# Attention weights staged in four pieces, query and key first, behind the identity alone

## The edit

The constants are loaded in two parts: the identity in front of the attention weights, with a semaphore of its own on which TensorE's warm-up waits, and the rest behind them. The attention weights are loaded and split in four pieces of 512 columns: query and key for kc 0 and 1 (pieces 0 and 1), value and output for kc 0 and 1 (pieces 2 and 3). The products of k and q wait for pieces 0 and 1 alone, those of v and of the output projection for 2 and 3. All other pieces are numbered two higher and keep their buffers; a piece that reuses a buffer waits for those that lay in it. ScalarE splits pieces 0 to 3 ahead of the two turns of batch 0; VectorE makes the low part of piece 0, GpSimd those of 1, 2 and 3. VectorE waits for the rest of the constants where it first uses them.

```diff
--- before.py
+++ after.py
@@ -75,21 +75,21 @@
         up.3.0 k_turn.1.2
         """,
     "ACT": """
-        piece.0.0 piece.1.0 turn.1.0 turn.0.0 piece.3.0 piece.2.0 k.0.0 q.0.0 k.1.0 piece.4.0 q_split.0.0
-        v.1.0 q.1.0 mask.1.0 piece.5.0 v.0.0 mask.3.0 ln1_apply.0.1 k_turn.0.0 mask.5.0 mask.7.0 k_turn.1.0
-        turn.0.1 turn.1.1 wide.0.0 q_split.1.0 piece.7.0 mask.9.0 mask.11.0 mask.15.0 mask.13.0 wide.1.0
-        k.0.1 q.0.1 piece.6.0 q_split.0.1 at.0.0 piece.8.0 mask.1.1 at.1.0 mask.3.1 q.1.1 k.1.1 wide.0.1
+        piece.0.0 piece.1.0 piece.2.0 piece.3.0 turn.1.0 turn.0.0 piece.5.0 piece.4.0 k.0.0 q.0.0 k.1.0 piece.6.0 q_split.0.0
+        v.1.0 q.1.0 mask.1.0 piece.7.0 v.0.0 mask.3.0 ln1_apply.0.1 k_turn.0.0 mask.5.0 mask.7.0 k_turn.1.0
+        turn.0.1 turn.1.1 wide.0.0 q_split.1.0 piece.9.0 mask.9.0 mask.11.0 mask.15.0 mask.13.0 wide.1.0
+        k.0.1 q.0.1 piece.8.0 q_split.0.1 at.0.0 piece.10.0 mask.1.1 at.1.0 mask.3.1 q.1.1 k.1.1 wide.0.1
         mask.5.1 k_turn.1.1 v.1.1 mask.7.1 k_turn.0.1 v.0.1 q_split.1.1 mask.11.1 turn.2.0 mask.9.1 turn.3.0
-        piece.9.0 ln1_apply.0.2 mask.15.1 gate.0.0 mask.13.1 gate.1.0 turn.0.2 turn.1.2 route.0.0 gate.2.0
+        piece.11.0 ln1_apply.0.2 mask.15.1 gate.0.0 mask.13.1 gate.1.0 turn.0.2 turn.1.2 route.0.0 gate.2.0
         k.0.2 q.0.2 wide.1.1 q_split.0.2 split.0.0 k_split.0.2 k.1.2 v.1.2 k_turn.0.2 at.0.1 at.1.1 v.0.2
         k_split.1.2 q.1.2 split.1.0 split.2.0 gate.3.0 gate.4.0 gate.5.0 k_turn.1.2 split.4.0 split.5.0
         split.3.0 wide.1.2 q_split.1.2
         """,
     "POOL": """
-        rstd1.0.0 piece.1.0 piece.2.0 rstd1.0.1 piece.3.0 piece.4.0 mask.1.0 piece.5.0 qk.0.0 mask.3.0
-        mask.7.0 mask.5.0 qk.1.0 piece.7.0 mask.11.0 mask.9.0 mask.15.0 mask.13.0 at.0.0 qk.0.1 at.1.0
-        mask.3.1 mask.1.1 piece.8.0 mask.5.1 rstd2.0.0 mask.7.1 qk.1.1 rstd1.0.2 piece.9.0 mask.15.1
-        mask.9.1 mask.13.1 mask.11.1 k_split.0.2 split.0.0 piece.6.0 weigh.1.0 qk.0.2 split.1.0 weigh.2.0
+        rstd1.0.0 piece.1.0 piece.2.0 piece.3.0 piece.4.0 rstd1.0.1 piece.5.0 piece.6.0 mask.1.0 piece.7.0 qk.0.0 mask.3.0
+        mask.7.0 mask.5.0 qk.1.0 piece.9.0 mask.11.0 mask.9.0 mask.15.0 mask.13.0 at.0.0 qk.0.1 at.1.0
+        mask.3.1 mask.1.1 piece.10.0 mask.5.1 rstd2.0.0 mask.7.1 qk.1.1 rstd1.0.2 piece.11.0 mask.15.1
+        mask.9.1 mask.13.1 mask.11.1 k_split.0.2 split.0.0 piece.8.0 weigh.1.0 qk.0.2 split.1.0 weigh.2.0
         qk.1.2 at.1.1 split.2.0 at.0.1 weigh.4.0 weigh.5.0 weigh.3.0 rstd2.0.1
         """,
     "DVE": """
@@ -105,8 +105,8 @@
         ln2_apply.0.1 blocks.1.1 mask.7.2 mask.6.2 ln1_stats.0.3 gate.8.0 q_split.1.2 gate.7.0
         """,
     "SP": """
-        load_x.0.0 consts.0.0 piece.0.0 piece.1.0 piece.3.0 piece.2.0 load_x.0.1 piece.5.0 piece.9.0
-        piece.4.0 piece.6.0 load_x.0.2 piece.7.0 small.0.0 piece.8.0 cw_store.0.0 cw_load.0.0 cw_load.1.0
+        load_x.0.0 consts.0.0 piece.0.0 piece.1.0 piece.2.0 piece.3.0 consts.1.0 piece.5.0 piece.4.0 load_x.0.1 piece.7.0 piece.11.0
+        piece.6.0 piece.8.0 load_x.0.2 piece.9.0 small.0.0 piece.10.0 cw_store.0.0 cw_load.0.0 cw_load.1.0
         cw_load.2.0 cw_load.4.0 load_x.0.3 cw_load.3.0
         """,
 }
@@ -337,7 +337,7 @@
         out_v = out.rearrange("b (s p) d -> b p s d", p=P)
 
 
-        cst_in, small_in, zeros_set = sem("cst_in"), sem("small_in"), sem("zeros_set")
+        ident_in, cst_in, small_in, zeros_set = sem("ident_in"), sem("cst_in"), sem("small_in"), sem("zeros_set")
         split_hi, SPLIT_HI = sem("split_hi"), nth("ACT", ("piece",))
         attn_split, SPLIT_DVE = sem("attn_split"), nth("DVE", ("piece",))
         split_lo, SPLIT_POOL = sem("split_lo"), nth("POOL", ("piece",))
@@ -487,10 +487,13 @@
 
 
         GU = 2 * KC * FF
-        staging = ([cw_all[:, 2 * j:2 * j + 2, :].rearrange("p a n -> p (a n)") for j in range(2)]
+        NA = 2 * KC
+        staging = ([cw_all[:, j, :] for j in range(NA)]
                    + [scores[:, 2 * j:2 * j + 2, :, :].rearrange("p a h n -> p (a h n)") for j in range(4)]
-                   + [x_mid[1 - j][:, :, :].rearrange("p s d -> p (s d)") for j in range(2)])
-        PIECES = [(w_qkvo[:, kc], 4 * D, wa_hi[:, kc], wa_lo[:, kc]) for kc in range(KC)]
+                   + [x_mid[1 - j][:, :, :].rearrange("p s d -> p (s d)") for j in range(2)]
+                   + [cw_all[:, 0:2, :].rearrange("p a n -> p (a n)"), cw_all[:, 2, :]])
+        PIECES = [(w_qkvo[:, kc, cs], 2 * D, wa_hi[:, kc, cs], wa_lo[:, kc, cs])
+                  for cs in (slice(0, 2 * D), slice(2 * D, 4 * D)) for kc in range(KC)]
         for s in range(0, SLOTS, 2):
             n = min(2, SLOTS - s)
             PIECES.append((w_gate_up[:, s * GU:(s + n) * GU], n * GU,
@@ -501,10 +504,10 @@
             PIECES.append((w_down[:, s * D:(s + n) * D], n * D,
                            wd_hi[:, s:s + n].rearrange("p s n -> p (s n)"),
                            wd_lo[:, s:s + n].rearrange("p s n -> p (s n)")))
-        NP, NS = len(PIECES), len(staging)
+        NP, NS = len(PIECES), len(staging) - 2
         staged = [sem(f"staged{n}") for n in range(NP)]
-        GATE_PIECE = [KC + i // 2 for i in range(SLOTS)]
-        DOWN_PIECE = [KC + (SLOTS + 1) // 2 + i // 4 for i in range(SLOTS)]
+        GATE_PIECE = [NA + i // 2 for i in range(SLOTS)]
+        DOWN_PIECE = [NA + (SLOTS + 1) // 2 + i // 4 for i in range(SLOTS)]
 
         def wait_split(eng, n):
 
@@ -531,15 +534,21 @@
                 if name == "load_x":
                     load_x(b)
                 elif name == "consts":
-                    sp.dma_start(cst[:, :], consts).then_inc(cst_in, 16)
+                    if i == 0:
+                        sp.dma_start(cst[:, 0:C_CAUSAL], consts[:, 0:C_CAUSAL]).then_inc(ident_in, 16)
+                    else:
+                        sp.dma_start(cst[:, C_CAUSAL:], consts[:, C_CAUSAL:]).then_inc(cst_in, 16)
                 elif name == "small":
                     sp.dma_start(bias_sb[:, :], bias.partition_broadcast(P)).then_inc(small_in, 16)
                     sp.dma_start(wr[:, :, :], w_router).then_inc(small_in, 16)
                 elif name == "piece":
-                    if i >= NS:
-                        wait_split(sp, i - NS)
+                    if i == NS:
+                        wait_split(sp, 0)
+                        wait_split(sp, 1)
+                    elif i > NS:
+                        wait_split(sp, 2)
                     src, cols, _, _ = PIECES[i]
-                    sp.dma_start(staging[i % NS][:, 0:cols], src).then_inc(staged[i], 16)
+                    sp.dma_start(staging[i][:, 0:cols], src).then_inc(staged[i], 16)
                 elif name == "cw_store":
                     sp.wait_ge(cw_turned, b + 1)
                     for g in range(SUBS):
@@ -591,7 +600,7 @@
             def weights_high(n):
                 _, cols, hi, _ = PIECES[n]
                 act.wait_ge(staged[n], 16)
-                nc.scalar.activation(hi, staging[n % NS][:, 0:cols], ACT.Copy).then_inc(split_hi, 1)
+                nc.scalar.activation(hi, staging[n][:, 0:cols], ACT.Copy).then_inc(split_hi, 1)
 
 
             act.wait_ge(zeros_set, 1)
@@ -678,7 +687,7 @@
                 elif name == "mask":
 
                     if b == 0:
-                        wait_split(act, KC + (i % SM) // 2)
+                        wait_split(act, NA + (i % SM) // 2)
                     act.wait_ge(filled, FILLED["scores", i, b])
                     wait_filled(act, "values", (i // 4 - 2) % 4, b if i >= 8 else b - 1)
                     nc.scalar.activation(scores[:, i % SM, :, :].rearrange("p h q -> p (h q)"),
@@ -725,7 +734,7 @@
                 if name == "piece":
                     pool.wait_ge(split_hi, SPLIT_HI["piece", i, 0])
                     _, cols, hi, lo = PIECES[i]
-                    nc.gpsimd.tensor_tensor(lo, staging[i % NS][:, 0:cols], hi.bitcast(f32), ALU.subtract)\
+                    nc.gpsimd.tensor_tensor(lo, staging[i][:, 0:cols], hi.bitcast(f32), ALU.subtract)\
                         .then_inc(split_lo, 1)
                 elif name == "rstd1":
                     pool.wait_ge(var1_ready, VAR1["ln1_stats", 0, b])
@@ -825,7 +834,6 @@
                         last = nc.vector.tensor_scalar(norm1[:, s, :], x_in[b % XB][:, s, :], rstd1[:, s:s + 1],
                                                        shift1[:, s:s + 1], ALU.mult, ALU.add)
                     last.then_inc(norm1_ready, 1)
-                    dve.wait_ge(cst_in, 16)
                 elif name == "turn":
                     dve.wait_ge(turn_hi, TURN_HI["turn", i, b])
                     dst, hi = (xa_lo, xa_hi) if i < 2 else (xt_lo[b % 2], xt_hi[b % 2])
@@ -876,6 +884,7 @@
                         last = nc.vector.transpose(blocks[:, j * n:(j + 1) * n], src[:, j, 0:n])
                     last.then_inc(blocked, 1)
                 elif name == "state":
+                    wait_for(dve, cst_in, 16)
```

(8 more changed lines are left out.)

## What the kernel has to compute

```python
x = L0_attn_x                                   # (16, 512, 256)
xn = layernorm(x)
q, k = elu(xn @ Wq.T) + 1, elu(xn @ Wk.T) + 1   # 16 heads of 16
v = xn @ Wv.T
# per head, over the tokens i in order:
#   kv_sum += k_i v_i^T ; k_sum += k_i ; out_i = (q_i kv_sum) / (q_i . k_sum + EPS)
x = x + out @ Wo.T
y = layernorm(x)
scores = sigmoid(y @ gate_w.T)                  # groups, then 4 of 8 experts, weights cw
x = x + sum_e cw[:, e] * ((silu(y @ Wg[e]) * (y @ Wu[e])) @ Wd[e]) + shared(y)
```

## Baseline

| | us |
|---|---|
| time, median of 3 runs | 1012.54 |
| the runs | 1011.27, 1012.54, 1014.08 |
| time of the profiled execution | 1011.97 |
| its span in the trace | 1010.2 |
| TensorE busy in the span | 986.5 (98%) |
| VectorE busy | 880.6 (87%) |
| GpSimd busy | 591.8 (59%) |
| ScalarE busy | 445.8 (44%) |

### Profiler output for the unedited kernel

One profiled execution on the slowest core, in us unless ns is written; L12 is line 12 of the kernel. 1 busy time (PEld: TensorE's weight loads), 2 busy tenths in 40 slices (PEclk: granted clock), 3 DMA queues, 4 the chain that ended last, 5 costly groups with the idle time before them and its releaser, 6 DMA issues.

```text
span 1010.2 us, 25366 instructions
## 1 busy us (share of the span) xinstructions
PE 986.5 (98%) x10037; PEld 847.7 (84%) x10037; DVE 880.6 (87%) x1832; ACT 445.8 (44%) x778; POOL 591.8 (59%) x468
## 2 busy tenths in 40 slices
PE   6899999999999999999999999999999999999998
PEld 5677888888888888888888888888888888888887
DVE  5998999898998989989898998989989898998564
ACT  6765343354544445343354543445453354432322
POOL 5765655657454674655647454675555647454654
PEclk9999999999999999999999999999999999999999
DMA  7002434445352453434335342453324434241421
GB/s 256 2 2 75 103 75 121 83 105 121 82 123 56 135 107 107 100 75 120 86 105 116 80 125 60 120 123 105 96 75 121 90 105 96 70 110 50 119 74 53
DMA packets 235172, 96.67 MB, mean 96 GB/s; under 512 B 161712, under 2 KB 217520, under 8 KB 235056
## 3 DMA queue, kind: packets, MB, share of 16 engines
q1 hardware_dynamic: 235056, 95.07, 37.1%
HBM read 66.60 MB, written 28.44 MB: 94 GB/s over the span
## 4 chain that ended last, share of the span: by engine, by line
PE 93%; DVE 2%; POOL 2%; issue 1%; DMA 1%; ACT 1%; SPq 0%; DVEq 0%; POOLq 0%; ACTq 0%
PE bank L1033 57%; PE y_bank L1033 21%; PE bank L1169 6%; PE bank L1152 5%; PE bank L1185 2%; PE bank L1131 1%; PE bank L1199 1%; DMA cw_all<-in_w_qkvo 1%; POOL h_lo L770 0%; DVE cum L898 0%; DVE scores L905 0%; POOL et L767 0%; POOL wa_lo L728 0%; DVE den L913 0%; POOL wg_lo L728 0%
## 5 line engine op out<-in xcount | busy, mean ns | idle before, releaser
L767 POOL TENSOR_TENSOR et<-et,cw_all 128x512 f32<-128x512 f32 x124 | 160.7, 1312 | 137.6 <-DVE et L1007 126.4
L1033 PE MATMUL bank<-xt_hi,wg_hi 128*128 128x512 f32 x576 | 234.9, 408 | 0.3 <-DVE scores L905 0.2
L1033 PE MATMUL bank<-xt_hi,wg_lo 128*128 128x512 f32 x576 | 227.9, 396 | 0.0
L1033 PE MATMUL bank<-xt_lo,wg_hi 128*128 128x512 f32 x576 | 227.9, 396 | 0.0
L770 POOL TENSOR_TENSOR h_lo<-et,h_hi 128x512 fp32r<-128x512 f32 x142 | 181.4, 1303 | 53.1 <-ACT h_hi L716 52.8
L905 DVE TENSOR_TENSOR scores<-bank,cst 128x512 f32<-128x512 f32 x240 | 152.4, 680 | 21.4 <-PE bank L1152 20.8
L1033 PE MATMUL y_bank<-wd_hi,h_hi 128*128 128x256 f32 x576 | 164.6, 286 | 0.0
L1033 PE MATMUL y_bank<-wd_lo,h_hi 128*128 128x256 f32 x576 | 161.4, 280 | 0.0
L1033 PE MATMUL y_bank<-wd_hi,h_lo 128*128 128x256 f32 x576 | 161.2, 280 | 0.0
L716 ACT ACTIVATE h_hi<-et 128x512 fp32r<-128x512 f32 x144 | 86.3, 628 | 147.8 <-POOL et L767 91.8
L707 ACT ACTIVATE et<-bank 128x512 f32<-128x512 f32 x144 | 84.1, 596 | 130.6 <-PE bank L1033 94.4
(11 more groups left out here) (141 smaller groups left out, 2004.9 us busy)
## 6 DMA issues: line engine op xcount, KB each, us to landing
cw_all<-cw_dram SPq DMA_DIRECT2D x124, 256.0 KB, 4.2
x_dram<-blocks SPq DMA_DIRECT2D x112, 128.0 KB, 3.3
out_y<-x_mid SPq DMA_DIRECT2D x32, 256.0 KB, 4.0
x_in<-in_x SPq DMA_DIRECT2D x15, 512.0 KB, 4.0
num_t<-x_dram SPq DMA_DIRECT2D x15, 512.0 KB, 4.4
expo<-x_dram SPq DMA_DIRECT2D x13, 512.0 KB, 4.1
k_dram<-blocks SPq DMA_DIRECT2D x52, 96.0 KB, 2.7
k_tok<-k_dram SPq DMA_DIRECT2D x13, 384.0 KB, 3.9
```

The source lines that it names most:

```text
L767: nc.gpsimd.tensor_tensor(et[:, i % ET, :], et[:, i % ET, :], weights, ALU.mult).then_inc(weighed, 1)
L1033: ins = nc.tensor.matmul(dst, l, r, start=first and n == 0, stop=last and n == 2, skip_group_check=shared)
```

## Measured

The kernel needs nearly the same time, 0.17% less.

The kernel after took 1010.51 us (median of 18 runs, 1008.89 to 1013.06), the kernel before 1012.64 (18 runs, 1009.99 to 1014.08). The ratio is 0.9983, with a 95% interval of 0.9977 to 0.9990: 1.0 to 2.3 us less. It is a small gain, clear of noise and inside the band of 0.3%. The profiled execution took 1008.9 us, its span is 1007.1.

The account below looks back on a forecast made before the run. TensorE was taken to wait for the attention weights at the start, then for the input's split. A 1.5 us earlier start, less losses, left 1.2 us net: 1012.5 - 1.2 = 1011.3 us, range 1009.4 to 1013.4.

Parts of the forecast that it names:

- What bounds the start, and what replaces it: First 14 us: TensorE waits for attention weights until 13.95 us; afterwards for the normalised input's split, before at 13.30 us.
- The size of the gain at the start: First products: turns 0.7 us earlier with the identity sooner, so products start at about 12.6 us, a gain of 1.5 us.
- The weights of key and query, put about 3 us earlier than 13.95: Start: 512-column pieces take about half of 1.07 and 2.37 us and arrive earlier, so weights are ready about 3 us earlier.
- the two value pieces ahead of the input on ScalarE: Strongest way to slower: they land late and hold the turns, VectorE and GpSimd wait on each other; 1016 us, chance 0.04.
- That the second sequence, behind the same bytes, lands as before: VectorE's statistics of the second sequence still begin at 14.47 us, when its load lands, and the first key result stands behind.
- What is lost behind the start: Behind the first products: VectorE's wait leaves about 1.3 of 1.5 us, GpSimd's expert splits may take another 0.1; 1.2 net.
- Kept to the end because TensorE is full: Rest of the kernel: the 1.2 us net gain is kept to the end, as TensorE is full from there on.
- Within 0.3%: Whole kernel: time changes by no more than 0.3%, chance 0.84; faster by over 0.3% 0.12, slower by over 0.3% 0.04.

## Looking back

### Why the prediction was right in its direction, and where it missed

The measured cause of the gain: the first key product starts 2.30 us earlier (11.78 against 14.08 us), and GpSimd's row of expert splits, which had room and begins 0.93 us earlier itself, lets 2.02 us of that through to 42 us; 2.03 are left at 192 us. With the identity alone put in front the product started at 13.01 and the kernel took 0.9987 of the time (0.9978 to 0.9996); with the four pieces alone it started at 13.16 and the time was 0.9999 (0.9990 to 1.0008). At 42 us these two led by 1.08 and 0.87 us, together 1.95 against the 2.02 of both. The times of both kernels and the lead in the traces agree within the interval (1.0 to 2.3 us).

- **What bounds the start, and what replaces it.** The prediction said that the product waited for the weights, and would then wait for the split of the normalised input. That held: GpSimd's split of the second piece ended at 13.95 us before, and after the change VectorE's split of the input releases the product. The first of these waits wasn't a firm one: in a second trace of the order before (with transposes added far behind the start) GpSimd was done at 13.57 us, the input's split at 13.83, and the product started at 13.89.
- **The size of the gain at the start: this step missed.** It was put at 1.5 us, with the turned input split only 0.7 us earlier; ScalarE began that at 9.82 instead of 11.40 us, 1.58 earlier. Before, ScalarE was rounding its second weight piece until 11.50 us, and after the change the pieces came sooner than thought: with less ahead of it in the queue the first was there at 6.44 instead of 9.18 us. The weights of key and query, put about 3 us earlier than 13.95, were ready at about 9.8, 4.2 earlier (an estimate: GpSimd's first split starts at 8.46 and one takes 1.29). All four were rounded by 9.92 us, so the two value pieces ahead of the input on ScalarE, which a slower kernel would have had to come from, cost little: TensorE's eight transposes ran from 8.90 to 9.94 us, so half of them were done at about 9.4 and ScalarE's start at 9.82 came at most 0.4 us late (an estimate from these rows). The identity alone brought even whole pieces 0.5 to 1.1 us forward (8.09 us against 8.63 and 9.18 in two traces of the order before). The size of 2.30 has its scatter too: with the products held for all four pieces, an edit that doesn't touch the input, its split ended at 12.39 instead of 11.73 us.
- **That the second sequence, behind the same bytes, lands as before: missed.** Its statistics began at 13.83 instead of 14.47 us, and at 13.87 with either half of the change. Two executions of the order before gave 14.47 and 14.21, so some of the 0.6 us is scatter; why the rest came is not settled. It bears on the gain, as GpSimd's row goes on behind these statistics. From their start to their last small step they take 1.93 us undisturbed (3.76 to 5.69, the first sequence), so that this step could come at 15.76 and came at 15.85; with the load as before it would come at about 16.4, 0.55 us later, and delays of this row come through in full (below). The lead at 42 us would then be about 1.5 us and not 2.02 (an estimate from these rows).
- **What is lost behind the start.** A loss of 0.3 us was forecast (1.5 to 1.2), and 0.28 was measured (2.30 to 2.02). It was laid on VectorE's wait and on GpSimd's expert splits, and GpSimd's part proved to be the firm one: 1.3 us more GpSimd work, with the product start as early as after the change, made the row 0.71 us later (16.80 against 16.09 us) and the mark at 42 us 0.72 us later. Before the change the row had room: there it once began 0.64 us later (17.66 against 17.02 us) with the mark at 42.25 against 42.35. That the size fits is luck in part, since the early second sequence kept the loss small: without it the loss would be about 0.8 us by the estimate above. Holding back the products by 1.24 us cost 1.00 us there. Both rows are now at their limit, so that a next step has to shorten both.
- **"Kept to the end because TensorE is full": true for this change, but not for the reason given alone.** The four pieces alone led by 0.87 us at 42 us and were 0.42 us behind at 72 us, and the time didn't move (0.9999). In between, TensorE's clock, granted at the lower level for part of 38 to 42 us (mean 0.57), lay on the first products of the second batch; in the kernels before and after it lay in 34 to 38 and 32 to 36 us, where VectorE set the pace. With transposes that kept the clock at 1.00 the same kernel led the kernel before with those transposes by 0.46 and 0.47 us at 42 and 72 us, and the whole change led it by 1.89 and 1.91. How often each kernel has the clock fall in one place or the other was not measured, since each kernel left one trace.

The sum of the prediction was 1.2 us, the measured difference of the medians 2.1, the interval 1.0 to 2.3: the direction and the new wait were right, and the gain at the start was sized at two thirds of the 2.30 us measured. "Within 0.3%" was the likeliest case and is what came.

### What to carry to other kernels

Where the first product waits for a load and its preparation, cut the load to what that product reads and put nothing in front that it doesn't need; both parts count, the bytes ahead and the width of the piece, and here they added up to 2 us once, not per batch. When the weights come off the chain, ask which rows are next (here the split of the input, then GpSimd's queue) and size the gain by them; an early start is worth only what the slower row lets through. Follow a lead through marks in later batches before trusting a time: a change too small for one run shows in the traces, and so does the place where it is lost. Take a second trace of the same order to know the scatter (here 0.2 us in the start before, 0.5 us in the landing of the first piece).

### What the runs showed of the hardware

**The clock's place matters more than its fall.** TensorE's granted clock went to the lower level once in the sparse stretch behind the first batch. It cost nothing that can be measured where TensorE waited for VectorE (before, with and without the added transposes: 42.35 and 42.25 us, 71.60 and 71.61 us), and 1.29 us were lost where the projections of the next batch were due (lead of the four pieces alone from 0.87 to -0.42 us, after TensorE had been busy for 1.93 of the 4 us before the fall; with the transposes from 0.56 to 0.46). A second kernel, whose key and query products waited for all four pieces, lost 1.19 us (1.02 to -0.17) with the clock down at the same place. 29 transposes in gaps kept it at 1.00. In the Trainium skill, "TensorE: Matmul & The Clock Gate", Part 1, says that the gate has these two levels and goes by how busy TensorE has lately been; this case's traces agree, with 1.00 throughout when the gaps were filled and 0.57 over 4 us when not.

**VectorE and GpSimd hold each other up.** A running sum on VectorE takes 1.20 us with GpSimd idle (at 508.90 us of the kernel before). Before, it began together with a split on GpSimd and ended 1.1 us behind it; after, it began first and the split took longer (before: VectorE, GpSimd; after: the same):

```profile
25.93 3.43 DVE L898 TENSOR_TENSOR_SCAN cum<-cst,kf 128x512 f32<-128x512 f32 x1
```

```profile
25.91 2.37 POOL L728 TENSOR_TENSOR wg_lo<-scores,wg_hi 128x1024 fp32r<-128x1024 f32 x1
```

```profile
23.66 1.65 DVE L908 TENSOR_TENSOR_SCAN cum<-cst,kf 128x512 f32<-128x512 f32 x1
```

```profile
24.18 3.26 POOL L737 TENSOR_TENSOR wg_lo<-scores,wg_hi 128x1024 fp32r<-128x1024 f32 x1
```

The pair takes 3.45 us from first start to last end before (25.91 to 29.36) and 3.78 after (23.66 to 27.44), so the order changed which engine waited, not that one did. (The later sum also stood beside GpSimd's masking instruction until 24.23.) In the Trainium skill, "GPSIMD Engine Reference", 1. Specifications, says that GpSimd shares its SBUF interfaces with VectorE and meets its instructions with two SBUF inputs there, as this sum has; the four durations agree. No run here took the overlap away. Something like it sits in the start: in all nine traces the last small step of the second sequence's statistics on VectorE begins 0.06 or 0.07 us before GpSimd's first expert split ends, whether that end is at 15.88 or at 17.48 us.

**Half a microsecond, now and then.** One batch took 60.87 us in some steps of a trace and 60.42 in others of the same trace; the longer ones had one idle time of 0.4 to 0.5 us ahead of a score product. From the waits of TensorE in the kernel before, 130.78 to 191.65 us (engine, line, waited for: us, times, longest):

```profile
PE bank L1152 <- issue: 0.4, 1, 0.4
```

The kernel before had this in 616.89 to 677.76 and in 799.12 to 859.98 us, the kernel after didn't in the same steps, and so its profiled span is 3.1 us shorter although the change's own lead is 2.0. What causes it is open.
